# A ring of loads issued by one engine, or by two

## The edit

The sync engine issues the loads of `w`, of slots 0 and 2 in every round, and as before the last round's pieces of slot 3 and parts of chunk 96. ScalarE, which issued only the small load of `w`, now issues after it the 84 left rows and the loads of slots 1 and 3. The waits on `mask_ready` ahead of each load keep their values.

```diff
+        def load_slots(queue, slots):
+            for s in slots:
+                queue.dma_start(x_ring[:, s, :, :],
+                                x_rows[:, s * GROUP:(s + 1) * GROUP, :]).then_inc(x_loaded[s], 16)
+            with queue.Fori(ROUND, LAST_ROUND, ROUND) as first:
+                for s in slots:
+                    queue.wait_ge(mask_ready, first + (masks_up_to((s + 1) * GROUP - 1) - ROUND))
+                    queue.dma_start(x_ring[:, s, :, :],
+                                    x_rows[:, bass.ds(first + s * GROUP, GROUP), :]).then_inc(x_loaded[s], 16)
+            for s in slots:
+                if s == SLOTS - 1:
+                    continue
+                queue.wait_ge(mask_ready, masks_up_to(LAST_ROUND - ROUND + (s + 1) * GROUP - 1))
+                c = LAST_ROUND + s * GROUP
+                queue.dma_start(x_ring[:, s, :, :], x_rows[:, c:c + GROUP, :]).then_inc(x_loaded[s], 16)
+
         @block.sync
         def _(sp):
             sp.dma_start(w[:, 0:CHUNKS, :], w_rows).then_inc(w_loaded, 16)
-            sp.dma_start(x_edge[0:REST, :], xT[WHOLE:FIELDS, :]).then_inc(rest_loaded, 16)
-            (the same three loops over all slots)
+            load_slots(sp, range(0, SLOTS, 2))
             sp.wait_ge(mask_ready, masks_up_to(LAST_ROUND - 1))
...
             act.dma_start(w[0:REST, CHUNKS, :], W[WHOLE:FIELDS, :]).then_inc(w_loaded, 16)
+            act.dma_start(x_edge[0:REST, :], xT[WHOLE:FIELDS, :]).then_inc(rest_loaded, 16)
+            load_slots(act, range(1, SLOTS, 2))
```

## What the kernel has to compute

```python
# x0: (1024, 12500) int32, W: (12500, 16) float32
m = (x0 > 0).astype(W.dtype)
s = m @ W
q = m @ jnp.sum(W * W, axis=-1)
y = 0.5 * (jnp.sum(s * s, axis=-1) - q)
```

## The kernel as it stood

| | before |
|---|---|
| time, median of 3 runs | 132.13 us (132.04 to 132.27) |
| span of the profiled execution | 130.3 us |
| VectorE busy | 74.1 us (57%) |
| TensorE busy | 51.7 us (40%) |
| bytes moved, mean rate | 52.05 MB, 400 GB/s |
| packets of the sync engine's queue, share of 16 DMA engines' span | 95.2% |
| chain that ended last: loads of `x_ring` | 83% |

### Its profile

One profiled execution on the slowest core, in us unless ns is written; L12 is line 12 of the kernel. 1 busy time (PEld: TensorE's weight loads), 2 busy tenths in 40 slices (PEclk: granted clock), 3 DMA queues, 4 the chain that ended last, 5 costly groups with the idle time before them and its releaser, 6 DMA issues.

```text
span 130.3 us, 2013 instructions
## 1 busy us (share of the span) xinstructions
PE 51.7 (40%) x784; PEld 38.4 (29%) x784; DVE 74.1 (57%) x115; POOL 3.9 (3%) x6
## 2 busy tenths in 40 slices
PE   0000038860623623623623624623624624624671
PEld 0000036640422422422422412422413412412450
DVE  0399999770752752752752752752742752742984
POOL 0280000000000000000000000000000000000000
DMA  4999999999999999999999999999999999999930
GB/s 111 387 428 408 448 433 408 438 443 397 433 443 413 433 443 413 433 438 418 433 438 418 418 448 423 413 443 428 418 443 428 413 443 433 413 430 408 391 142 1
DMA packets 4663, 52.05 MB, mean 400 GB/s; under 512 B 736, under 2 KB 992, under 8 KB 1588
## 3 DMA queue, kind: packets, MB, share of 16 engines
q1 hardware_dynamic: 4562, 52.00, 95.2%
q10 hardware_dynamic: 98, 0.01, 0.1%
HBM read 52.00 MB, written 0.00 MB: 399 GB/s over the span
## 4 chain that ended last, share of the span: by engine, by line
DMA 83%; DVE 10%; SPq 3%; issue 2%; DVEq 0%
DMA x_ring<-xT_dram 83%; DVE masks L176 9%; SPq L104 1%; SPq L121 1%; DVE sums L212 1%; DVEq L188 0%; SPq L102 0%; SPq L101 0%; DVE sums L218 0%; SPq L111 0%; DVE y L222 0%; DVEq L197 0%
## 5 line engine op out<-in xcount | busy, mean ns | idle before, releaser
L176 DVE TENSOR_SCALAR masks<-x_ring 128x1024 bf16<-128x1024 int32 x96 | 59.9, 688 | 48.4 <-DMA x_ring<-xT_dram 48.4
L229 PE MATMUL acc<-wq_parts,masks 128*128 (+1 forms) x776 | 51.2, 222 | 57.6 <-DVE masks L176 52.0
L229 PEld LDWEIGHTS acc<-wq_parts,masks 128*128 128x128 bf16 x776 | 38.0, 119 | 70.8 <-issue 59.0
L229 PE MATMUL acc<-wq_parts,mask_rest 84*128 84x51 bf16 x8 | 0.5, 220 | 18.1 <-DVE mask_rest L176 18.1
L229 PEld LDWEIGHTS acc<-wq_parts,mask_rest 84*128 84x128 bf16 x8 | 0.4, 117 | 18.1 <-DVE wq_parts L173 18.1
L156 DVE TENSOR_TENSOR w_left<-w,wq_parts 128x1568 f32<-128x1568 f32 x1 | 4.3, 4266 | 0.0
L154 DVE CAST wq_parts<-w 128x1568 bf16<-128x1568 f32 x1 | 1.0, 979 | 5.5 <-DMA w<-W_dram 5.5
L142 POOL TENSOR_TENSOR w_sq<-w 128x1568 f32<-128x1568 f32 x1 | 3.6, 3587 | 4.7 <-DMA w<-W_dram 4.7
L160 DVE TENSOR_TENSOR wq_parts<-w_left,wq_parts 128x1568 bf16<-128x1568 f32 x1 | 1.8, 1794 | 0.0
L163 DVE TENSOR_REDUCE q<-w_sq 128x98 f32<-128x1568 f32 x1 | 1.8, 1777 | 0.0
L158 DVE CAST wq_parts<-w_left 128x1568 bf16<-128x1568 f32 x1 | 1.0, 978 | 0.0
(11 more groups left out here) (4 smaller groups left out, 0.4 us busy)
## 6 DMA issues: line engine op xcount, KB each, us to landing
x_ring<-xT_dram SPq DMA_DIRECT2D x23, 2048.0 KB, 16.8
x_ring<-xT_dram SPq DMA_DIRECT2D x1, 1024.0 KB, 14.6
x_ring<-xT_dram SPq DMA_DIRECT2D x2, 512.0 KB, 15.9
w<-W_dram SPq DMA_DIRECT2D x1, 776.0 KB
x_edge<-xT_dram SPq DMA_DIRECT2D x1, 336.0 KB
x_edge<-xT_dram SPq DMA_DIRECT2D x1, 256.0 KB, 16.5
x_edge<-xT_dram SPq DMA_DIRECT2D x2, 128.0 KB, 16.3
w<-W_dram ACTq DMA_DIRECT2D x1, 5.2 KB
```

The lines of the kernel that those rows point to most:

```text
L176: nc.vector.tensor_scalar(dst, src, 0.0, None, ALU.is_gt).then_inc(mask_ready, 1)
L229: last = nc.tensor.matmul(acc[:, j, 0:PARTS * COLS], mask[:, j * P:(j + 1) * P], weights, start=start, stop=stop, skip_group_check=True)
```

## Forecast, written ahead of the run

The prediction took the kernel as bound by its DMA engines, already kept full by one queue. 0 us for bytes, 0 for the start, 0 to 0.3 for the end and perhaps tenths either way gave 132.15 us, range 131.4 to 133.0.

## Measured

About level: a run takes 0.43% more time than it did.

The change made the kernel slower by 0.43%: 132.73 us against 132.34 us in the same comparison, ratio 1.0043 with a 95% interval of 1.0027 to 1.0059. By the ratio, which is worked out from all the runs of both, that is 0.57 us (0.36 to 0.78); the two medians are 0.39 us apart, inside that interval. The span of the profiled execution rose from 130.3 to 130.9 us.

What follows compares the result with a forecast made beforehand.

Steps and rivals of the forecast that it cites:

- no change was its likeliest outcome: Whole kernel: time within 0.2% of before, chance 0.38.
- slower the next: Whole kernel: slower by over 0.2%, chance 0.35; faster by over 0.2% had 0.27.
- the DMA engines bound the kernel: Middle of the run: DMA engines always busy at 425 to 432 GB/s, VectorE busy half of it.
- one queue already fills them: All traffic comes from one queue that keeps the engines full; 52.0 MB before and after, 0 us for bytes.
- 0 for the start: Start: first cast up to 1 to 1.8 us late, first refill about 22 us, still in time; 0 us.
- some tenths either way: How the engines take turns between two queues: perhaps some tenths of a us either way, priced by no row.
- slots would land in pairs: Ring: slots 0 and 1 land together, then 2 and 3, pairs about 9.8 us apart, not one every 4.9 us.
- The end, put at 0 to 0.3 us: Last round: slots 0 and 1 land near 115.6 us, slot 2 about 120.6, last piece 125.50; 0 to 0.3 us.
- The strongest way to a loss: Start: w late enough that first refills reach drained queues, about 1 us idle and never made up, 133.1 us.

## Afterwards

### Why the forecast held in size but missed the cause

The main cause of the measured loss is that the load of the 84 left rows moved to ScalarE's queue. It writes 84 partitions, and while it runs beside the ring's loads, a 16 KB packet of the ring takes 0.77 us instead of 0.62. Behind w on the sync engine's queue the rows were through by 5.84 us, and 17 ring packets started meanwhile; on ScalarE's queue they were drawn out from 5.42 to 10.97 us, and 100 did. The rate was 348 GB/s from 6 to 12 us where it had been 421; by 12 us 0.264 MB were missing, 0.62 us at the 428 GB/s that the engines move later, and the kernel never gets them back because its DMA engines are full until 124 us. Moving these rows alone, with the ring left on one queue, cost 0.42 us (ratio 1.0032, 1.0016 to 1.0047). Splitting the ring with the rows kept behind w cost nothing that can be measured (1.0004, 0.9989 to 1.0019).

The forecast was 132.15 us, with 131.4 to 133.0 as its range; no change was its likeliest outcome and slower the next. The time is inside the range, on the slower side. That it lies there is luck in part: the sum had no term for what happened, only a width left open for the queues' turns. Step by step:

- That the DMA engines bound the kernel and that one queue already fills them was right. With half the ring on a second queue they moved 428 GB/s in the middle, and 425 to 432 with one. For the ring itself the ratio of 1.0004, with the ring split and the rows behind w, bears this out; it doesn't cover what the moved rows cost.
- "0 for the start" is the step that failed: by 12 us the start had cost 0.62 us. I looked only at who might be late, and expected w to land 1 to 1.8 us later. It landed at 5.39 us, 0.14 us earlier. The rows were the ones drawn out, and they slowed the ring's packets. I had counted a byte as costing the same whichever queue it comes on, and had left "some tenths either way" to how the engines take turns. It is not the turns: 128 rows on all partitions took turns one for one with ring packets at 432 GB/s.
- That slots would land in pairs was wrong for the changed kernel: ScalarE's queue fell behind at the start (VectorE waited for slot 3 until 29.98 us, not 26.21), and the slots then came one by one, some 4.9 us apart, as before. With the rows put back on the sync engine's queue they did come in pairs, eight masks every 9.8 us, at a ratio of 1.0010 (0.9997 to 1.0023). So the part that mattered, that pairs cost nothing that can be measured, was right.
- The end, put at 0 to 0.3 us, added nothing that needs a term of its own. The last piece came 0.48 us late, but VectorE had waited 0.57 us for it, and the engines were still 0.74 busy at 124 to 126 us where they had been 0.49. That is the debt of the start. The end as it was forecast, with slots in pairs, came only with the rows put back: seven masks from 120.47 us, and the last piece at 125.67 us, 0.17 us later than before.
- The strongest way to a loss, refills that reach drained queues, did not happen: the first refill went out at 20.42 us, and the DMA share from 12 to 26 us was 1.00.

### What to carry to other kernels

In a kernel that is bound by DMA from start to end, look at the GB/s of each stretch beside the busy share: here engines that were 0.99 busy at 348 GB/s instead of 421 lost 0.62 us that no later stretch gave back. A second issuing engine brought nothing where one queue already filled the engines (ratio 1.0004), and what cost time was the load that came along with it. In this kernel the small load that covers only part of the partitions did best behind another load of the same queue, where its 84 rows were through by 5.84 us, before most of the ring's packets ran. Widened to all 128 partitions it cost nothing on ScalarE's queue either, even with half as many bytes again (ratio 0.9986).

### What the runs showed that I had not expected

While the 84 rows ran, the engines took turns between the two queues by packets, not by bytes: from 8 to 10 us ScalarE's queue got 31 packets, 28 of them rows of 4 KB, and the sync engine's 30, which is 0.16 against 0.49 MB. ScalarE's queue, with the small packets at its head, therefore fell behind: VectorE waited for slot 1 of the first round until 22.02 us and for slot 3 until 29.98, and the slots kept coming one by one for the rest of the run. With the rows put back and the ring still split, slots 0 and 1 were masked without a pause from 17.89 us, slots 2 and 3 from 26.46, and the slots came in pairs to the end. And a load of 0.52 MB to all 128 partitions was cheaper than one of 0.34 MB to 84 of them: on the same queue the kernel took 0.9986 of the time before with the first and 1.0043 with the second. The ring was slow beside the 84 rows even in the kernel before: the 17 of its packets that started meanwhile took 0.85 us at the median, where 0.62 is usual.
